# Transposing a mixture's gates by an element-wise store in place of TensorE

## What was changed

The stores of the gates read them where VectorE writes them, one store for each tile of 128 tokens, and write each element to its transposed place in memory. The turns on TensorE and VectorE's copy of the second mixture are left out. The first mixture keeps its own. The bank SA, which held the turned gates, is now free for a second layer once the router's hidden values are read.

```diff
-            sp.wait_ge(wT_read, 2)
-            sp.dma_start(w_rows[:, :], wT[1:Q, :]).then_inc(w_stored, 16)
-            sp.wait_ge(w_stored, 16)
+            sp.wait_ge(gate_w, TILES * 2)
+            for t in range(TILES):
+                sp.dma_start(w_rows[0:E - 1, t * P:(t + 1) * P].rearrange("e p -> p e"), gates[:, t, 1:E],
+                             allow_slow_non_contiguous=True).then_inc(w_stored, 16)
+            sp.wait_ge(w_stored, 16 * TILES)
...
                     if j == WEIGHTS_AT:
                         gate_weights(1)
-                    if j == ROWS_AT:
-                        gate_rows(1)
...
                         elif Y_BANK_OF[q] == SA_AS_Y:
-                            pe.wait_ge(wT_read, 2)
+                            pe.wait_ge(router_relu, 2)
...
-                    if j == WT_AT[1]:
-                        turn_gates(1)
```

More of the change, by code:

```diff
@@ L1374 @@
 HIGH_AT = {2 * q + 1: q for q in SECOND_SPLITS}
-WT_AT = [5, 3]
+WT_AT = [5]
 BIAS_BEHIND, BIAS_MM_AT = 3, 9
-WEIGHTS_AT, ROWS_AT, BIAS_AT = 2, 4, 8
+WEIGHTS_AT, BIAS_AT = 2, 8
 COMBINE_AT = [5, 11, 12, 13, 14, 15, 16, 17]
```

## What the kernel has to compute

```python
logits = jax.nn.relu(xf @ Wr1 + br1) @ Wr2 + br2
gates = jax.nn.softmax(logits, axis=-1)
tg, ti = jax.lax.top_k(gates, K)                 # K = 2 of E = 8
tg = jax.nn.softmax(tg / K, axis=-1)
out = jax.nn.silu(xf @ Ws1 + bs1) @ Ws2 + bs2
for e in range(E):
    h = jax.nn.silu(xf @ We1[e] + be1[e]) @ We2[e] + be2[e]
    w = jnp.sum(tg * (ti == e), axis=-1)
    out = out + w[:, None] * h
```

## The kernel as it stood

| | |
|---|---|
| time, median of three | 109.05 us (109.05 to 109.18) |
| profiled execution, its own time | 108.85 us |
| span of its cores | 107.0 to 107.1 us on cores 0 to 3, 97.7 to 98.0 us on cores 4 to 7 |
| granted TensorE clock | 0.833 to 0.837 on cores 0 to 3, 0.997 to 1.000 on cores 4 to 7 |
| TensorE busy | 100.9 us (94%) |
| VectorE busy | 75.0 us (70%) |
| ScalarE busy | 66.3 us (62%) |

### One profiled run, no edit

How to read it: one execution, slowest core, us unless ns; L and a number is a source line. 1 busy time by engine, 2 the same in 40 slices (tenths; PEclk the granted TensorE clock), 3 DMA queues, 4 the chain that set the end, 5 groups by cost and what they waited for, 6 DMA issues and landing times.

```text
span 107.1 us, 1966 instructions; the slowest of 8 cores (97.7 to 107.1 us)
## 1 busy us (share of the span) xinstructions
PE 100.9 (94%) x686; PEld 95.0 (89%) x686; DVE 75.0 (70%) x264; ACT 66.3 (62%) x142; POOL 8.3 (8%) x23
## 2 busy tenths in 40 slices
PE   6988999999999999999999999999999997999690
PEld 6976999999999998989979999999999996986580
DVE  5563978282896497858876874667899588774772
ACT  4186693573473471777557957866767718866760
POOL 1000000054000000037400000000000000030000
PEclk9999988888888888888888888888888888888888
DMA  3999999970000000000000000471000000000001
GB/s 77 158 291 305 302 326 326 309 259 2 0 9 0 0 0 0 0 6 0 0 0 3 0 0 0 92 209 51 0 0 0 6 0 0 0 0 0 3 0 49
DMA packets 2617, 7.45 MB, mean 70 GB/s; under 512 B 296, under 2 KB 944, under 8 KB 2480
## 3 DMA queue, kind: packets, MB, share of 16 engines
q1 hardware_dynamic: 2464, 7.27, 23.0%
q10 hardware_dynamic: 144, 0.07, 0.2%
HBM read 7.19 MB, written 0.14 MB: 68 GB/s over the span
## 4 chain that ended last, share of the span: by engine, by line
PE 81%; DVE 6%; DMA 6%; issue 2%; SPq 2%; ACT 1%; DVEq 0%
PE y L1121 17%; PE z L1048 8%; PE z L1049 8%; PE z L1050 8%; DMA w_raw<-w 6%; PE y L1035 4%; PE y L1049 3%; PE y L1048 2%; PE y L1050 2%; PE y L1180 2%; PE y L1217 2%; PE z L1056 2%; PE z L1152 2%; DVE xh L564 1%; PE z L1285 1%
## 5 line engine op out<-in xcount | busy, mean ns | idle before, releaser
L420 ACT ACTIVATE hidden<-z,early_params 128x256 f32<-128x256 f32 x72 | 30.1, 472 | 20.3 <-PE z L1050 18.7
L1048 PE MATMUL z<-xT_hi,w_hi 128*128 128x256 f32 x64 | 20.7, 324 | 0.0
L1050 PE MATMUL z<-xT_hi,w_lo 128*128 128x256 f32 x64 | 19.4, 303 | 0.0
L1049 PE MATMUL z<-xT_lo,w_hi 128*128 128x256 f32 x64 | 19.4, 303 | 0.0
L1121 PE MATMUL y<-w_raw,hidden 128*128 128x128 f32 x136 | 19.1, 304 | 0.0
L1121 PEld LDWEIGHTS y<-w_raw,hidden 128*128 128x128 f32 x136 | 18.6, 219 | 0.1
L1048 PEld LDWEIGHTS z<-xT_hi,w_hi 128*128 128x128 f32 x64 | 14.0, 218 | 0.3
L1049 PEld LDWEIGHTS z<-xT_lo,w_hi 128*128 128x128 f32 x64 | 14.0, 219 | 0.1
L1050 PEld LDWEIGHTS z<-xT_hi,w_lo 128*128 128x128 f32 x64 | 14.0, 218 | 0.0
L758 DVE TENSOR_TENSOR h_lo<-hidden,h_hi 128x512 fp32r<-128x512 f32 x14 | 9.7, 691 | 2.6 <-ACT h_hi L448 2.4
L691 DVE SCALAR_TENSOR_TENSOR x_res<-y,half_gates,x_res 128x128 f32<-128x128 f32 x16 | 4.9, 346 | 5.9 <-PE y L1121 5.8
(11 more groups left out here) (265 smaller groups left out, 201.4 us busy)
## 6 DMA issues: line engine op xcount, KB each, us to landing
w_raw<-w SPq DMA_DIRECT2D x8, 512.0 KB, 10.5
side_params<-side SPq DMA_DIRECT2D x1, 1285.0 KB, 16.2
w_raw<-w SPq DMA_DIRECT2D x2, 256.0 KB, 4.5
w_bc<-w_rows SPq DMA_DIRECT2D x1, 512.0 KB, 5.4
w_bc<-w_rows SPq DMA_DIRECT2D x1, 384.0 KB, 6.3
out<-x_res SPq DMA_DIRECT2D x2, 64.0 KB, 1.6
early_params<-early SPq DMA_DIRECT2D x1, 107.0 KB, 3.0
x_res<-x ACTq DMA_DIRECT2D x1, 64.0 KB, 2.2
```

What stands on the lines that cost most here:

```text
L420: last = act.activation(h_of(q, i + n2), z[j % Z_BANKS][:, n2 * TOK:(n2 + 1) * TOK], ACT.Silu, bias=bias1(q, i + n2))
L1048: pe.matmul(dst, hi, m_hi, start=start, stop=False)
L1049: pe.matmul(dst, hi, m_lo, start=False, stop=False)
L1050: return pe.matmul(dst, lo, m_hi, start=False, stop=stop)
```

## A guess before measuring

The prediction took the kernel as bound by TensorE, running the expert products back to back. With the stores hidden, 109.05 - 0.26 = 108.8 us; range 108.5 to 111.5 us, chances 0.43 faster, 0.27 same, 0.30 slower.

## Measured

Slower: a run takes 9.8% more time than it did.

| | before | after |
|---|---|---|
| time, median | 109.11 us | 120.43 us |
| ratio, 95% interval | | 1.098 (1.091 to 1.105) |
| span of the profiled core | 107.1 us | 119.1 us |
| TensorE busy | 100.9 us | 104.2 us |
| first combination that reads the broadcast starts at | 74.03 us | 87.38 us |

The kernel became 9.8% slower. The granted TensorE clock of a core is not the same in every execution: with all eight near 1.0, as happened on the chip of the experiments, the kernel before takes 100.0 to 100.5 us, and the experiments are set beside those executions.

The account below looks back on a forecast made before the run.

Parts of the forecast that it names:

- the price of the stores: Two element-wise gate stores, starting near 61.7 us: 5 to 9 us for both with issue and confirmation, expected to be hidden.
- The row with 24 ns: Profile row of queue 10's small packets, 512 bytes each: about 24 ns per packet, giving 2.7 us for 112 elements per engine.
- The rival that was named: Element price near 100 ns: stores 12.7 us, 3.7 us past the room, kernel near 112.5 us; chance of slower 0.30.
- The room of 3.2 us before TensorE or the tail waits: Broadcast of the gate rows may come about 3.2 us later at no cost, which allows 9.0 us for the stores.
- three idle times of VectorE: Around the combinations: 1.1 us between broadcast landing and first combination, 0.84 us idle just behind it, 1.25 us before the last.
- The gain: Gate turns between first and second layer's products leave TensorE's chain of waits: 0.26 us less; VectorE's copy is off the chain.

## Looking back

### Why the prediction was wrong

**The cause of the loss.** The two element-wise stores are 1792 writes of four bytes, packed into 7 KB of memory on each core, and they take 11 to 22 us to be finished (11.4 us on the fastest core, 21.5 us on the slowest, from the first store's issue to the broadcast's). Before, the row store took 1.4 us. VectorE needs the rows that are read back from there; its first combination moved from 74.03 to 87.38 us, 13.35 us later, and the kernel's end moved by 12.0 us in the profiled executions (107.1 to 119.1, each on its slowest core). That the addresses do it, and not the number of packets, is shown by a pair of kernels that differ in the addresses alone: with the elements packed 1.142 times the time of before (1.134 to 1.149), with 64 bytes from one to the next 1.008 times (0.998 to 1.018), at 11.0 to 19.8 us against 5.1 to 7.1 us for the same stores. Why packed writes are slow, and whether a core's own writes or those of the other seven hold it up, isn't shown: no kernel was run in which one core stores alone.

**The step that failed: the price of the stores.** The prediction took 24 ns for a packet from a queue whose packets held 512 bytes, reckoned 2.7 us for 112 elements on each engine, and widened that to 5 to 9 us with issue and confirmation. For elements with room between them this was good: their packets were over within 1.6 us of the first one's start, and the stores took 5.1 to 7.1 us in all. For the packed ones it was far too low: 21.5 us on the slowest core of the changed kernel, against 9 us at most. What the waiting engine sees is when the stores count as done, and most of the time passed after the packets: the last one on that core ended at 69.1 us, the stores were done at 83.6. The row with 24 ns could tell nothing of that, since each of its packets filled 512 bytes of its own. The packets weren't all untouched either: on the three slowest cores they took 25.6 to 61.4 us of engine time, on the other five 13.3 us.

The Trainium skill, DMA: Bandwidth & Descriptors, section Anatomy of one DMA — SWDGE (gpsimd) path, says of a DMA issued by GpSimd that its final descriptor has to wait for the data write, and that this "can cause a surprisingly long delay especially when the write target is HBM". For these stores, issued by SyncE, this case's trace agrees, with 1759 of 1824 packets begun by 65 us and the stores done at 83.6. The Trainium skill, DMA: Bandwidth & Descriptors, section Specifications, gives 512 bytes as the size below which the DMA does a read-modify-write. All elements here are below it, packed or spread, so that size alone doesn't separate the 11.0 to 19.8 us from the 5.1 to 7.1; whether such read-modify-writes hold each other up when they are neighbours isn't shown.

**The rival that was named.** The prediction named one way to a slower kernel: 100 ns for each of 112 elements, 12.7 us for the stores, 112.5 us in all. It had the right direction and not the mechanism. A price for each element wherever it lands is refuted by the 5 to 7 us with the elements spread. The time also fell short, since 21 us is longer than 12.7, and the range ended at 111.5 us.

**The room of 3.2 us before TensorE or the tail waits.** The prediction held that the broadcast might come 3.2 us later at no cost, from three idle times of VectorE. That was far too small for what came, and no run tested its size. On the slowest core the first combination came 13.35 us later and the end 12.0 us later, so 1.35 us net was made up. That is less than 3.2 us, but not a test of the room alone: behind the long wait TensorE's granted clock was 0.50 for several microseconds, which takes away from what the room gave. The two slowest cores are also not the same one (core 3 before, core 7 after); core 3 ended 10.2 us later (107.1 to 117.3).

**What the prediction left out: harm to those who don't wait.** It reckoned with a loss only for those who wait for the rows. With the stores made at the same time but read by nobody, the kernel took 105.44 us against 99.71 us without them, 5.7 us more, at a granted clock of 0.967 and above on all cores, from one execution of the first. ScalarE stood still for 4.0 us in it with no releaser in its own core's trace, and in the changed kernel for 4.9 us; TensorE had stops of its own with no releaser, 2.23 and 1.08 us in the middle of a product, beside what it waited for ScalarE. An instruction packet of 16 KB that falls near these stops took 0.9 to 2.1 us by core in the kernel before, 2.6 to 11.0 us in the changed one, and 0.9 to 1.9 us with 64 or 512 bytes from one element to the next. So instruction loading is held up by the packed stores; that the engines stood for just that isn't shown, and on the slowest core of the changed kernel ScalarE went on at 77.1 us, 4 us before its core's packet ended. Nor can this be added to the 12 us: in the changed kernel the hole at 74 to 78 us lies ahead of the longer wait for the rows, and overlaps in its effect with it.

**The gain.** Taking the two turns and the copy away did about what the chain of waits said, 0.26 us: with nothing but that, and rows at hand, 99.71 and 99.86 us against 99.99 to 100.50 us of the kernel before, all at a granted clock near 1.0. That agrees with the reading of the chain and doesn't prove it, as the kernel before alone scatters by 0.5 us. It is a fortieth of the loss, and did not matter.

### What to carry to other kernels

A store that scatters single elements next to each other in memory can't be priced by packets: it counts as done long after its last packet (14.5 us on the slowest core), and took two to three times as long with 4 bytes from one element to the next as with 64. To turn something small on its way to all partitions, work on an engine (0.26 us here) is cheap beside it; if a transfer must do it, longer runs help (256 runs of 28 bytes, packed into 7 KB, were done in 2.0 to 4.4 us), as does room between the elements. What it costs to read such runs or spread elements back as rows was not run. Before such a store goes in, ask also who else uses memory at that time, since those who wait for nothing of it lose too.

### What the runs showed of the hardware

- Packed writes of four bytes slow down others on the way to memory. In the changed kernel the earlier a core's stores were done, the longer its broadcast took to land: 11.9 us on core 6, the first, then 8.8, 8.6, 6.6, 6.4, 4.7 and 4.6, and 3.7 us on core 7, the last. Core 6 and core 7 ended within 3 us of each other (84.7 and 87.3 us). Core 6 had no stores of its own under way by then, so the cores hold each other up, or share what is held up; which memory they share wasn't tried.
- With the elements spread, the 1824 packets took 13.2 to 13.4 us of engine time on every core, summed over 16 engines. Packed, they took the same on half of the cores and still landed 11.0 to 14.4 us after the issue, against 5.1 to 7.1; on the other half they took up to 49.3 us. A DMA row that is no longer busy doesn't mean that its data has arrived.
- Each element is a packet of its own: 1792 elements and 32 packets more. The Trainium skill, DMA: Bandwidth & Descriptors, section Rules for kernel authors, says that a pattern not contiguous in its last dimension becomes one descriptor for each element; this count agrees.
- A few microseconds without work cost TensorE more than themselves, twice in the changed kernel. It was busy for 2.4 of the 4 us from 74 to 78, at a granted clock of 0.81, and got 0.50 from 80 to 82 us; it was all but idle from 82 to 88 us, and got 0.50 again from 88 to 92 us, with work at hand.
